# Small VectorE operations of a graph attention kernel given to GpSimd and spread in time, with one product in another PSUM bank

### Which function is being tuned?

```python
h = jnp.maximum(_layernorm(x, axis=-1), 0.0)
agg = adj @ h                                    # layer 0: message passing and a GRU cell
msg = jax.nn.relu(agg @ W_msg.T + b_msg)
gi, gh = msg @ W_ih.T + b_ih, h @ W_hh.T + b_hh  # each split into r, z, n
r, z = sigmoid(i_r + h_r), sigmoid(i_z + h_z)
n = jnp.tanh(i_n + r * h_n)
x = x + (1.0 - z) * n + z * h

h = jnp.maximum(_layernorm(x, axis=-1), 0.0)     # layer 1: cosine attention
norm2 = jnp.linalg.norm(h, axis=1, keepdims=True)
cos = beta * (h @ h.T) / (norm2 @ norm2.T + EPS)
masked = cos + (1.0 - adj) * NEG
x = x + softmax(masked, axis=1) @ h
```

### What was edited?

- The inverse roots of the second norm (maximum, first guess, three Newton steps), the key factors, the value scales and the products kept for the flag are GpSimd operations, 16 counted ones a block, in `inverse_roots`. On GpSimd a Newton step has four operations; on VectorE it had three.
- The values are scaled once into `h1` by ScalarE (f32), turned to f16 by another ScalarE operation, and their low half is one VectorE subtraction a block in place of one scaled subtraction for each tile.
- Statistics, their aggregation, the means, the candidate's part and the gate are separate steps with semaphores and slots of their own, and the tables have new slots for nearly all steps.
- `constants()` and the first `own_max` stand between the first and the second group of the first layer norm, and ScalarE makes one activation of a scratch column at its start.
- The last block's product for r is made in an aggregation bank (`AGG[NB % 2]`); the denominators use the other one.
- Of the loads after the first block, 17 are used whole where 18 were (the first entry of `WHOLE_LOADS` falls in the first block, which is whole in both).

```diff
@@ -26,7 +26,7 @@
 MRING, PB = 2, 3
 AHEAD = 3
 GROUPS = ((0, 4), (4, 12), (12, 32))
-WHOLE_LOADS = ((5,), (0, 1, 3, 5, 7), (3, 5), (3, 5), (3, 5), (3, 5), (3, 5), (3, 5, 6))
+WHOLE_LOADS = ((4, 5, 6), (0, 3, 5, 6), (3, 5), (3, 5), (3, 5), (3, 5), (3, 5), (3, 5, 6))
 LN_EPS, EPS, NEG = 1e-5, 1e-7, 1e9
 H_SCALE, A_SCALE, Q_SCALE, K_SCALE = 2.0 ** 8, 2.0 ** 10, 2.0 ** 8, 2.0 ** 2
@@ -37,32 +37,34 @@
 STEP = {
-    "sums taken": 0, "h turned": -12, "msg product": 0, "hT": -1, "msgT": 1, "r, z and hn products": 2,
-    "r, z and hn": 4, "in product": 4, "reset part": 5, "kept part": 7, "candidate's argument": 6, "candidate": 8,
-    "gate": 8, "gru turned": 9, "residual": 9, "norms": 14, "invert": 12, "invert again": 14, "normalise": 14,
-    "values high": 21, "keys turned": 15, "keys high": 18, "keys low": 20, "values low": 27, "norms kept": 16,
-    "h parts": -1, "centred": 13,
+    "sums taken": 0, "h turned": -11, "msg product": 0, "hT": -6, "msgT": 1, "r, z and hn products": 2,
+    "r, z and hn": 4, "in product": 4, "reset part": 7, "kept part": 8, "candidate's argument": 7, "candidate": 10,
+    "gate": 8, "gru turned": 9, "residual": 9, "norms": 16, "values high": 26, "keys turned": 15, "keys high": 20,
+    "keys low": 21, "values low": 33, "norms kept": 17, "h parts": -1, "centred": 14, "candidate's part": 8,
+    "statistics": 9, "aggregated": 9, "means": 9, "inverse": 15, "inverse's end": 15, "lengths": 16, "values": 26,
 }
 QUERY_STEP = {
-    "h1 normalised": 20, "queries turned": 23, "queries high": 23, "queries low": 25,
+    "h1 normalised": 22, "queries turned": 23, "queries high": 25, "queries low": 25,
 }
 PRE_STEP = {
...
-    "sums taken": 5, "h turned": -3, "msg product": 7, "hT": 9, "msgT": 14, "r, z and hn products": 11,
-    "r, z and hn": 16, "in product": 16, "reset part": 14, "kept part": 15, "candidate's argument": 19,
-    "candidate": 23, "gate": 21, "gru turned": 27, "residual": 22, "norms": 25, "invert": 33, "invert again": 35,
-    "normalise": 35, "values high": 40, "keys turned": 41, "keys high": 39, "keys low": 42, "values low": 49,
-    "norms kept": 42, "h parts": 9, "centred": 25,
+    "sums taken": 4, "h turned": -4, "msg product": 5, "hT": 1, "msgT": 11, "r, z and hn products": 11,
+    "r, z and hn": 13, "in product": 20, "reset part": 15, "kept part": 14, "candidate's argument": 16,
+    "candidate": 20, "gate": 19, "gru turned": 28, "residual": 20, "norms": 27, "values high": 40, "keys turned": 42,
+    "keys high": 33, "keys low": 41, "values low": 48, "norms kept": 41, "h parts": 4, "centred": 26,
+    "candidate's part": 19, "statistics": 20, "aggregated": 20, "means": 20, "inverse": 29, "inverse's end": 30,
+    "lengths": 36, "values": 40,
 }
 MASK_LEAD = 1
-ADD, EXP, SUM, LOW, WEIGH = 1, 6, 6, 6, 13
+OPS = 16
+ADD, EXP, SUM, LOW, WEIGH = 1, 6, 8, 6, 14
 SPACING, TAIL_SPACING = 8, 4
 SUMMED = NT - R
@@ -202,7 +206,7 @@
     GA, GB, GC = ps[:, 2, :], ps[:, 3, :], ps[:, 4, :]
     LOG = [ps[:, 5, :], ps[:, 6, :]]
     OUT = ps[:, 7, :]
-    DEN = AGG[NB % 2]
+    DEN = AGG[(NB - 1) % 2]
     s_x = [sem(f"x_loaded{m}") for m in range(len(GROUPS))]
     s_w = sem("weights_loaded")
@@ -236,19 +240,26 @@
     s_rps = sem("r_product")
     s_r = sem("r_ready")
     s_nps = sem("in_product")
+    s_reset = sem("reset_part_ready")
     s_t = sem("n_argument_ready")
+    s_kept = sem("kept_part_ready")
+    s_gate = sem("candidate_part_ready")
     s_n = sem("n_ready")
     s_g = sem("gru_ready")
     s_gps = sem("gru_turned")
     s_x1 = sem("x1_ready")
+    s_stats = sem("stats_ready")
+    s_aggr = sem("means_and_variances_ready")
     s_mean = sem("means_ready")
     s_z1 = sem("z1_ready")
+    s_va = sem("variances_ready")
     s_n2 = sem("norms_squared_ready")
+    s_inv = sem("step_of_inverse_roots_done")
     s_hs = sem("h1_scale_ready")
     s_h1n = sem("h1_normalised")
     s_vh = sem("vals_hi_ready")
     s_vl = sem("vals_lo_ready")
-    s_n2taken = sem("norms_squared_taken")
+    s_h1 = sem("h1_ready")
     s_qps = sem("queries_turned")
     s_qh = sem("q_hi_ready")
     s_ql = sem("q_lo_ready")
@@ -345,6 +356,10 @@
     def width(b):
         return P * BLOCKS[b]
+    def r_bank(b):
+        return (GC if b < NB - 1 else AGG[NB % 2])[:, 0:width(b)]
     def cols(b):
         return slice(P * TILE0[b], P * (TILE0[b] + BLOCKS[b]))
@@ -411,10 +426,43 @@
         nc.gpsimd.memset(ones16[:, :], H_SCALE).then_inc(s_id, 1)
         nc.gpsimd.memset(p_sum[:, :], 0.0).then_inc(s_id, 1)
+        def inverse_roots(g):
+            b = BLOCKS[g]
+            y, t, a = ln_y[:, 0:2 * b], ln_t[:, 0:2 * b], ln_va[:, 0:2 * b]
+            pool.wait_ge(s_n2, g + 1)
+            pool.wait_ge(s_va, g + 1)
+            if g:
+                pool.wait_ge(s_h1, g)
+            nc.gpsimd.tensor_scalar(ln_va[:, b:2 * b], n2[:, 0:b], 1e-30, None, ALU.max).then_inc(s_inv, 1)
+            pool.wait_ge(s_inv, OPS * g + 1)
+            nc.gpsimd.tensor_scalar(y.bitcast(i32), a.bitcast(i32), -0.5, float(0x5F3759DF), ALU.mult, ALU.add).then_inc(s_inv, 1)
+            for k in range(2, 14, 4):
+                pool.wait_ge(s_inv, OPS * g + k)
+                nc.gpsimd.tensor_tensor(t, y, y, ALU.mult).then_inc(s_inv, 1)
+                pool.wait_ge(s_inv, OPS * g + k + 1)
+                nc.gpsimd.tensor_tensor(t, t, a, ALU.mult).then_inc(s_inv, 1)
+                pool.wait_ge(s_inv, OPS * g + k + 2)
+                nc.gpsimd.tensor_scalar(t, t, -0.5, 1.5, ALU.mult, ALU.add).then_inc(s_inv, 1)
+                pool.wait_ge(s_inv, OPS * g + k + 3)
+                nc.gpsimd.tensor_tensor(y, y, t, ALU.mult).then_inc(s_inv, 1)
+            pool.wait_ge(s_inv, OPS * g + 14)
+            nc.gpsimd.tensor_scalar(part[:, nodes(g)], ln_y[:, b:2 * b], beta_part[:, :], None, ALU.mult)
+            nc.gpsimd.tensor_scalar(h_scale[:, 0:b], ln_y[:, 0:b], H_SCALE, None, ALU.mult).then_inc(s_hs, 1)
+            nc.gpsimd.tensor_tensor(norm_t[:, 0:b], ln_va[:, 0:b], ln_y[:, 0:b], ALU.mult).then_inc(s_inv, 1)
+            pool.wait_ge(s_inv, OPS * g + 15)
+            nc.gpsimd.tensor_tensor(norm_inv[:, nodes(g)], norm_t[:, 0:b], ln_y[:, b:2 * b], ALU.mult).then_inc(s_inv, 1)
+        pool.wait_ge(s_const, 1)
+        for g in range(NB):
+            inverse_roots(g)
     @block.scalar
     def _(act):
         act.dma_start(bias[:, :], b_in).then_inc(s_bias, 16)
         act.dma_start(bt[:, :], beta_in).then_inc(s_bias, 16)
+        act.wait_ge(s_id, 2)
+        nc.scalar.activation(first_use[:, :], ones[:, :], ACT.Relu)
         def h0_whole(m):
@@ -457,8 +505,9 @@
             w = width(g)
             act.wait_ge(s_rps, g + 1)
             if g:
+                act.wait_ge(s_kept, g)
                 act.wait_ge(s_g, g)
-            nc.scalar.activation(rT[:, 0:w], GC[:, 0:w], ACT.Tanh, bias=b_half[:, 0:1], scale=0.5).then_inc(s_r, 1)
+            nc.scalar.activation(rT[:, 0:w], r_bank(g), ACT.Tanh, bias=b_half[:, 0:1], scale=0.5).then_inc(s_r, 1)
             act.wait_ge(s_zps, g + 1)
             nc.scalar.activation(qn[:, 0:w], GB[:, 0:w], ACT.Identity, bias=b_half[:, 2:3], scale=0.5).then_inc(s_qn, 1)
             nc.scalar.activation(zT[:, 0:w], GA[:, 0:w], ACT.Tanh, bias=b_half[:, 1:2], scale=0.5).then_inc(s_z, 1)
@@ -471,7 +520,7 @@
             x1 = x1_own if o == OWN else x1_rest
             act.wait_ge(s_mean, o + 1)
             if o:
-                act.wait_ge(s_vl, o)
+                act.wait_ge(s_h1, o)
                 act.wait_ge(s_kps, o)
             for r in range(BLOCKS[o]):
                 last = nc.scalar.activation(z1[:, r, :], x1[:, r, :], ACT.Relu, bias=mean_neg[:, r:r + 1])
@@ -499,11 +548,17 @@
                 last = nc.scalar.activation(h1n[:, r, :], z1[:, r, :], ACT.Copy, scale=ln_y[:, R + r:R + r + 1])
             last.then_inc(s_h1n, 1)
+        def values(o):
+            act.wait_ge(s_hs, o + 1)
+            if o:
+                act.wait_ge(s_vl, o)
+            for r in range(BLOCKS[o]):
+                last = nc.scalar.activation(h1[:, r, :], z1[:, r, :], ACT.Copy, scale=h_scale[:, r:r + 1])
+            last.then_inc(s_h1, 1)
         def values_high(o):
-            act.wait_ge(s_hs, o + 1)
-            for r in range(BLOCKS[o]):
-                last = nc.scalar.activation(vals_hi[:, TILE0[o] + r, :], z1[:, r, :], ACT.Copy, scale=h_scale[:, r:r + 1])
-            last.then_inc(s_vh, 1)
+            act.wait_ge(s_h1, o + 1)
+            nc.scalar.activation(vals_hi[:, nodes(o), :], h1[:, 0:BLOCKS[o], :], ACT.Copy).then_inc(s_vh, 1)
         def probs(t):
             act.wait_ge(s_add, t + 1)
@@ -539,6 +594,8 @@
                 normalise()
             if s == QUERIES["queries high"]:
                 queries()
...
             if s in AT["values high"]:
                 values_high(AT["values high"][s])
             if s in AT["keys high"]:
@@ -655,75 +712,74 @@
             dve.wait_ge(s_qn, g + 1)
             if g:
                 dve.wait_ge(s_n, g)
```

(103 more changed lines are left out.)

### Where does the old version spend its time?

The page is one execution under the profiler, slowest core; times in us unless marked ns, Lnnn a source line. Parts: engine busy times, 40 slices in busy tenths (PEclk is TensorE's granted clock), DMA queues, the critical chain, the costliest instruction groups (busy, mean ns, idle before and its releaser), DMA issues.

```text
span 349.0 us, 5894 instructions; the slowest of 8 cores (346.0 to 349.0 us)
## 1 busy us (share of the span) xinstructions
PE 310.9 (89%) x1503; PEld 168.4 (48%) x1503; DVE 287.0 (82%) x633; ACT 202.7 (58%) x381; POOL 1.2 (0%) x9
## 2 busy tenths in 40 slices
PE   0759995999999999999999999999999999978563
PEld 0224442455445544554455444544455588765433
DVE  3388897579887998799888998899889987978753
ACT  0335803458557955785578556956696657355431
POOL 1000000000000000000000000000000000000000
PEclk9969998999999999999999999999999999998565
DMA  5999796469791899189937995699668970300001
GB/s 140 281 332 360 209 309 229 172 234 299 280 339 57 318 315 340 73 307 289 340 136 269 303 314 200 241 282 330 233 223 274 314 278 3 120 2 2 2 0 37
DMA packets 11125, 76.65 MB, mean 220 GB/s; under 512 B 1488, under 2 KB 1488, under 8 KB 2000
## 3 DMA queue, kind: packets, MB, share of 16 engines
q1 hardware_dynamic: 10800, 76.22, 65.3%
q10 hardware_dynamic: 288, 0.00, 0.0%
HBM read 75.96 MB, written 0.26 MB: 218 GB/s over the span
## 4 chain that ended last, share of the span: by engine, by line
DVE 50%; PE 19%; issue 17%; ACT 5%; DMA 4%; DVEq 3%; SPq 0%; ACTq 0%
DVE split_lo L616 10%; PE ps L933 6%; DVE p L635 5%; DVE mask_ring L759 4%; PE ps L943 4%; DVE p L772 4%; DMA xs<-x_nodes 4%; DVE p_lo L787 3%; DVE p_sum L781 3%; DVE xs L748 2%; PE ps L936 2%; PE ps L938 2%; PE ps L937 2%; ACT split_hi L434 2%; DVE stats L592 2%
## 5 line engine op out<-in xcount | busy, mean ns | idle before, releaser
L616 DVE SCALAR_TENSOR_TENSOR split_lo<-adj_ring,split_hi 128x1024 f16<-128x1024 f32 x76 | 90.8, 1217 | 4.5 <-ACT split_hi L434 2.5
L933 PE MATMUL ps<-adj_ring,h 128*128 128x512 f32 (+1 forms) x216 | 87.9, 545 | 0.0
L434 ACT ACTIVATE split_hi<-adj_ring 128x1024 f16<-128x1024 f32 x76 | 76.3, 1042 | 0.0
L936 PE MATMUL ps<-split_hi,h_hi 128*128 128x512 f16 (+1 forms) x172 | 60.9, 354 | 0.4 <-DVE split_lo L616 0.4
L937 PE MATMUL ps<-split_lo,h_hi 128*128 128x512 f16 (+1 forms) x172 | 60.9, 354 | 0.0
L938 PE MATMUL ps<-split_hi,h_lo 128*128 128x512 f16 (+1 forms) x172 | 60.9, 354 | 0.0
L933 PEld LDWEIGHTS ps<-adj_ring,h 128*128 128x128 f32 x216 | 40.1, 190 | 32.7 <-issue 29.7
L512 ACT ACTIVATE p_hi<-p,p_bias 128x512 f16<-128x512 f32 x32 | 22.9, 716 | 29.2 <-DVE p L772 29.2
L943 PE MATMUL ps<-msgT,wT 128*128 128x512 f32 (+1 forms) x54 | 26.5, 574 | 4.3 <-ACT msgT L454 3.6
L772 DVE SCALAR_TENSOR_TENSOR p<-ps,keys_part_of_logits,mask_ring 128x512 f32<-128x512 f32 x32 | 23.9, 747 | 6.2 <-PE ps L1014 4.0
L1027 PE MATMUL ps<-xs,p_hi 128*128 128x128 f16 x128 | 25.5, 232 | 3.0 <-DVE p_lo L787 3.0
(11 more groups left out here) (109 smaller groups left out, 410.3 us busy)
## 6 DMA issues: line engine op xcount, KB each, us to landing
adj_ring<-adj_t SPq DMA_DIRECT2D x62, 1024.0 KB, 9.0
mask_ring<-adj_t SPq DMA_DIRECT2D x8, 1024.0 KB, 6.8
xs<-x_nodes SPq DMA_DIRECT2D x1, 1280.0 KB, 17.6
xs<-x_nodes SPq DMA_DIRECT2D x1, 512.0 KB, 12.8
wT<-weights_t SPq DMA_DIRECT2D x1, 448.0 KB, 25.3
xs<-x_nodes SPq DMA_DIRECT2D x1, 256.0 KB, 3.1
out_nodes<-x_rest SPq DMA_DIRECT2D x1, 256.0 KB, 2.4
bias<-biases ACTq DMA_DIRECT2D x1, 3.5 KB, 3.3
```

What stands on the lines that cost most here:

```text
L434: nc.scalar.activation(split_hi[:, split_buffer(n), :], piece(n), ACT.Copy, scale=A_SCALE).then_inc(s_hi, 1)
L616: nc.vector.scalar_tensor_tensor(out=split_lo[:, split_buffer(n), :], in0=piece(n), scalar=A_SCALE, in1=split_hi[:, split_buffer(n), :], o ...
L933: last = nc.tensor.matmul(sums, lhsT=h0[:, j, :], rhs=piece(n)[:, part], start=j == 0, stop=j == NT - 1)
L936: nc.tensor.matmul(sums, lhsT=h0_hi[:, j, :], rhs=hi, start=j == 0, stop=False)
```

### What were the times without the change?

| | |
|---|---|
| time, median of 3 runs | 353.02 us (352.93 to 353.08) |
| profiled execution's own time | 351.41 us |
| its span | 349.0 us (cores 346.0 to 349.0) |
| TensorE busy | 310.9 us (89%) |
| VectorE busy | 287.0 us (82%) |
| ScalarE busy | 202.7 us (58%) |
| GpSimd busy | 1.2 us |
| low half of a piece, VectorE (L616) | 76 times, 1217 ns each |
| high half of a piece, ScalarE (L434) | 76 times, 1042 ns each |
| TensorE, one f32 product of 512 columns | 0.86 us in the chain of waits |
| TensorE, one f16 product of 512 columns | 0.21 us from one to the next (L1012 to L1014) |

### Faster or slower?

New time over old: 1.0362, so slower.

The changed kernel took 365.98 us (364.37 to 366.88, 4 runs) against 353.04 us (352.93 to 353.08, 4 runs) before: the ratio is 1.0362, 95% interval 1.0325 to 1.0399. It is 13 us slower, where 6.4 us less was forecast.

A forecast was written before the change was run, and what follows sets the result against it. The prediction took TensorE to set the pace between 60 and 300 us, with gains only where it stands still: 3 + 2.5 + 1 + 0.9 - 1, about 6.4 us less, thus 346.6 us, range 342.5 to 351.0 us.

The forecast's parts named there:

- GpSimd has more operations for it and I allow 1 us more: Last block's path, maximum to key factor: 3.0 us on VectorE before; inverse roots on GpSimd allowed 1 us more.
- The adverse case that was named: Last two blocks: GpSimd operations at three times VectorE's, roots 9 us, TensorE's clock drops, 355 us; chance of slower 0.08.
- The wait for the first message, 3 us off: Block 0: TensorE waits 3.6 us for msgT; moving the constants' seven small operations and one maximum earlier saves 3 us.
- The product for r in its own bank, 2.5 us off: Last block: r's product waited 2.7 us for the previous block's keys; own bank and freed VectorE save 2.5 us.
- The gate, 1 us off: TensorE's 3.4 us of waits for the gate may lose 1 us.
- One load less used whole, 0.9 us off: Four f32 products of 0.86 us become twelve f16 ones of 0.21, 0.9 us less for TensorE.
- The earlier table load, put at nothing: At the start: brings nothing, since TensorE's second batch still waits for x.
- Taking small operations from VectorE there buys little in itself: Between 60 and 300 us: TensorE sets the pace, busy 49.36 of 50 us from 150 to 200, VectorE 46.62.

### Why was the prediction wrong?

The forecast was 346.6 us, from 6.4 us less; the kernel took 365.98 us.

**Main cause: the inverse roots on GpSimd come late for ScalarE in the middle blocks, and ScalarE executes in order.** With the roots back on VectorE and all else as changed, the kernel took 347.58 us, 1.3% faster than before; with them on GpSimd it is 3.6% slower. The chain to the value scales took 13.5 to 13.9 us on GpSimd in each of the five middle blocks and 4.2 us on VectorE, for the same 16 operations. ScalarE stood 3.7 to 4.75 us for the scales in each of them, 26.5 us in all. Behind them in its stream stood the high halves of the adjacency pieces and the copy of the finished aggregation, aggT, for which TensorE waited 13.5 us.

**Where the time went.** Three stretches of each kernel's slowest core, in us: up to the second copy of an aggregation, from there to the last copy, and from there to the end.

| kernel | to the second copy | to the last copy | to the end | span |
|---|---|---|---|---|
| before | 89.1 | 220.5 | 39.4 | 349.0 |
| changed | 86.8 | 240.8 | 37.7 | 365.3 |
| changed, roots back on VectorE | 82.2 | 222.5 | 39.8 | 344.5 |
| changed, values five slots later | 86.0 | 226.7 | 37.4 | 350.1 |
| changed, one Newton step of three | 82.2 | 218.4 | 37.8 | 338.5 |
| before, roots on GpSimd | 91.9 | 240.8 | 40.4 | 373.1 |

The changed kernel lost 20.3 us in the middle and gained 2.3 us ahead of it and 1.7 us behind it; as a mean over the eight cores these are 18.5, 2.5 and 2.0 us. The whole loss lies where the prediction had no term.

**The full bill.** Between the slowest cores of the changed kernel (span 365.3 us) and of the one with the roots on VectorE (344.5 us) lie 20.8 us. TensorE has the same 1507 matmuls in both, but is busy for 314.1 and 306.8 us, 7.3 us more, and idle for 51.2 and 37.7 us, 13.5 us more. The idle time is mainly the wait for aggT. The longer busy time goes with the granted clock, which was 0.91 to 1.00 of full in the 40 us stretches from 60 to 300 us of the changed kernel and 1.00 in all of them with the roots on VectorE. As a mean over the eight cores it was 4.7 us more busy and 13.5 us more idle, so each us of standing cost a third to a half of one on top.

**The step that failed: "GpSimd has more operations for it and I allow 1 us more".** The prediction priced the roots on GpSimd at 1 us, on the last block's path, and put them at nothing in the middle blocks. It was wrong in size and, which weighs more, in place.

In size: in the last block the roots took 5.5 us from the maximum to the key factor, 2.3 us more than on VectorE before, with no operation held up. In the middle blocks the chain was much longer than its operations. A GpSimd operation on 128 x 8 values takes 0.20 us free, close to VectorE's 0.17, but 0.36 to 2.97 us when it is held by a VectorE operation with two tensors in SBUF; it then ends 0.06 to 0.17 us after that one. Free, the 16 operations took 5.7 us, so some 8 of the 13.9 us are such waiting (an estimate from these two figures). From 150 to 200 us of the kernel before, VectorE was busy for 46.62 of 50 us, some four fifths of it with such operations; the prediction used the first figure only to show that VectorE does not set the pace. The Trainium skill states this in SBUF — State Buffer, Summary: rules for kernel authors: of a VectorE instruction with two SBUF inputs and a GpSimd instruction that reads SBUF, the one that comes second is blocked until the first has finished. For GpSimd the trace agrees: 66 held operations had a median of 0.86 us, 90 free ones 0.20, and under VectorE operations with one tensor in PSUM they took at most 0.22. For VectorE it does not: its low halves that began while a GpSimd operation was running took 1217 ns like the others, and GpSimd operations that began up to 0.04 us ahead of a low half were held to its end. No run took VectorE's operations away; that they hold GpSimd's is read from these times.

In place: in the middle blocks the reader is ScalarE's step for the values, at a fixed place in its order. With that step five slots later and the roots still on GpSimd, each chain as long as before, the kernel took 352.35 us.

**The adverse case that was named had the right engine and the wrong place.** It had each chained operation at three times VectorE's, 9 us in all, hurting the last two blocks, for 355 us. In these two the chain to the value scales took 9.0 and 5.7 us, and the end of the kernel was still 1.7 us shorter than before. The loss came from the blocks ahead of them, at 13.5 to 13.9 us each.

**The wait for the first message, 3 us off: right, and more was to be had than the changed kernel kept.** The constants moved early and TensorE's 3.6 us wait for the first message is gone. The copy of the second aggregation began at 89.10 us before and at 82.19 with the roots on VectorE, 6.9 us earlier; 0.8 us of it was there at the first copy already (49.26 and 48.47). The load that is now split lies in this stretch too, and so does a slice in which the profile of the kernel before has the clock at 8 tenths, behind the wait; with the roots on VectorE there is none. How much each gave is not measured. In the changed kernel the second copy began at 86.82, only 2.3 us earlier: the first block's roots came late as well, ScalarE stood 5.3 us for them and TensorE 2.0 us for what ScalarE made of them.

**The product for r in its own bank, 2.5 us off: the wait fell, and what it gave hangs on the roots.** TensorE waited 2.7 us in the last block for the keys of the block before; in no changed kernel is there such a wait in the last block. From the last copy to the end the changed kernel took 1.7 us less than the kernel before, near the 2.5 less 1 that the prediction had for this part and the roots together. With the roots back on VectorE it took 0.4 us more than before: of its waits there, one of 3.5 us for the low half of the values, before the denominators, is new, and the one for the low half of the last probabilities is 3.8 us, where it was 3.0. The first of the two stands in the changed kernel as well. So in this last stretch, although some of its operations were held there too, having the roots on GpSimd was a gain of 2.1 us.

**The gate, 1 us off: nothing.** TensorE waited 3.4 us for it before, 3.6 us in the changed kernel and 3.9 us with the roots on VectorE.

**One load less used whole, 0.9 us off: not measured by itself.** What all parts but GpSimd's are worth together is 4.6 us (1.3% of 351.68, interval 0.8 to 1.8%), where the prediction had 3 + 2.5 + 1 + 0.9 = 7.4; between the second and the last copy these parts cost 2.0 us, and the prediction had no term for that.

**The earlier table load, put at nothing: right.** TensorE stood 15.1 us in all before its first products, in the kernel before and in the changed one.

**"Taking small operations from VectorE there buys little in itself": too low, as far as the runs go.** In the kernel with one Newton step nobody waits for GpSimd in the middle blocks. It took 340.82 us, 6.8 us less than with the roots on VectorE, as much as the whole gain that was forecast; the stretch between the second and the last copy was 4.0 us shorter, that to the end 2.0 us. Two steps of the computation are left out there, so this bounds what the move could have bought; what a full chain that nobody waits for would give was not measured.

### What carries over to other kernels?

- Before moving a chain of small operations to GpSimd, read what VectorE does in that stretch: if it is busy with operations that have two tensors in SBUF, price each link with the VectorE operation that it will meet, here up to ten times its free duration, and not with its own.
- Give each reader of the chain a place in its own engine's order that is later than the chain's end so priced, for every block and not for the last alone; five slots turned 3.6% slower into 0.1% here.
- Work taken off an engine that is not the pace-setter earned 2% at most here, while one late result in the stream of an in-order engine stalls all that stands behind it, and on TensorE the stalls cost clock on top.
- Cut the kernel into stretches at a marker that each version has (here a copy) before judging the terms of a sum: here the end of the changed kernel gained about what was forecast while the middle lost 20 us.

### What did the runs show of the hardware?

- GpSimd against VectorE: 0.20 us free and up to 2.07 us under one VectorE operation with two tensors in SBUF, ending with it; 2.97 us where two such operations came one behind the other. Five operations that began 0.03 to 0.04 us before a VectorE operation were held to its end all the same (1.30 us), and five that began 0.05 to 0.07 us before one were not (0.20 us).
- VectorE was not slowed: its low half took 1219 ns in the changed kernel and 1217 ns before, and 1217 ns as a mean of the 21 that began while a GpSimd operation was running.
- Of two VectorE operations of the same length, only the one with both tensors in SBUF holds GpSimd: p_lo (687 ns) does, k_lo (0.67 us, one tensor in PSUM) does not.
- The granted TensorE clock fell in some of the middle stretches with stalls of 2 to 3 us and not in all: 0.91 of full from 100 to 140 us of the slowest core of the changed kernel and 1.00 from 140 to 180 us, where TensorE stood as long; it was 1.00 in both with the roots on VectorE, where TensorE stood for 0.7 and 0.8 us.
